# SyncE's list of an attention group in another order: queries' operands first, context a group further ahead, mask and x in turn, writes last

## The chip, the cores and the metric

The kernel runs on all 8 cores of one Trainium2 chip, one launch, no exchange between the cores. The metric is the device time in microseconds of the slowest core. A core has TensorE (matmuls), VectorE, ScalarE, GpSimd and SyncE; SyncE computes nothing here, it issues every DMA of the kernel, one after the other, onto one queue that 16 DMA engines serve.

## The reference, cut to what matters

```
x = x + tanh(g_xattn) * attention(layernorm(x), ctx, ctx)     # 16 heads of 8, linear position bias, mask, softmax with 1 + sum
x = x + tanh(g_ffn) * ffn(layernorm(x))                       # batch norm over all tokens, product keys, 8 heads, top 8 of 1024 experts

Q = (query @ W_q.T) ; K = (keys @ W_k.T) ; V = (values @ W_v.T)          # keys = values = ctx
scores = einsum('bhqd,bhkd->bhqk', Q, K) * scale - slope_h * (query_pos - key_pos)
scores = where(mask == 0, -inf, scores)
e = exp(scores - max(scores)); attn = e / (1 + sum(e))
out = einsum('bhqk,bhkd->bhqd', attn, V) @ W_o.T
```

There are 128 sequences of 64 queries and 64 keys, of width 128. The batch norm of the second half needs the mean and variance over all 8192 tokens, so every core computes the attention of all sequences; the second half is divided, 1024 tokens to a core.

## The kernel before

The 8192 tokens lie in 64 tiles of 128 tokens (two sequences each). Four tiles make a group, so there are 16 groups, numbered 0 to 15; the attention runs as a software pipeline over steps of one tile (`step(k)`, four steps to a group), written out by hand on each engine. Of a tile, TensorE makes the scores (mask term L932, products L938), VectorE the maxima (L1310) and the differences (L1281), ScalarE the exponentials (L783), TensorE transposes them (L948), ScalarE copies them out of PSUM (L778), and TensorE multiplies with the values (L963). Two groups ahead the projections of queries and keys are made: ScalarE writes their upper half in float16 (`q_high` L705, `k_high`), GpSimd the rest (`q_low`, `k_low`) into one pair of tiles, QHL and KHL, of which there is one each.

Queries and keys then need another layout, heads apart on the partitions. They get it through DRAM: `q_to_dram(g)` (L375) and `k_to_dram(g)` (L380) write QHL and KHL to `q_d` and `k_d`, 256 KB each; `q_operands(g)` reads them back in six loads (L404), `k_operands(g)` in six (L390) and one for the key positions (L395). `q_high` of the next group may overwrite QHL only when `q_wr`, the landing of the write, has come; `scores` of a group wait for all 13 loads (`qk_in`).

SyncE's list is one loop over the groups (L446 to L463). Beside the operands and the writes it holds `load_ctx` (L370, 256 KB, the context of a group, split by ScalarE in `c_high`, L700, and GpSimd in `c_low`), `load_mask` (L366, 512 KB for two groups) and `load_x` (L361, 512 KB for two groups, whose statistics VectorE takes in L1164). SyncE takes its list strictly in order; where an entry waits for a semaphore, everything behind it waits.

After the attention come the batch norm, the choice of experts and their products, in which SyncE has nothing to do until the stores at the end.

Of the kernel before, what the change touches and what calls it, by code (L numbers as in the profile page):

```python
# [16 lines left out]
T = B * S // P  # L17
# [8 lines left out]
XPIECE = 8  # L26
# [4 lines left out]
G4 = 4  # L31
NG = T // G4
# [42 lines left out]
def wait(eng, sem, value):  # L75

    if value > 0:
        eng.wait_ge(sem, value)


def steps(eng, body, n):
    for i in range(n):
        body(i, i // 2, i % 2)
# [28 lines left out]
def gated_block(nc, x, ctx_T, kpos, mask_T, g_x, g_f, wq_T, wk_T, wv_T, wo_T, gamma, beta, w_ffn, keys_T,  # L112
# [10 lines left out]
    with es:  # L123
# [3 lines left out]
        def sem(name):  # L127
            return es.enter_context(nc.semaphore(name))
# [150 lines left out]
        mask_ok, scores_ok, max_ok, shifted, probs = (sem(n) for n in ("mask_ok", "scores_ok", "max_ok", "shifted", "probs"))  # L279
# [78 lines left out]
        @block.sync  # L358
        def _(sp):
            def load_x(n):  # L360
                sp.dma_start(X[:, XPIECE * n:XPIECE * n + XPIECE, :],  # L361
                             x_t[:, XPIECE * n:XPIECE * n + XPIECE, :]).then_inc(in_x[n], 16)

            def load_mask(n):
                wait(sp, mask_ok, XPIECE // G4 * (n - MASK_SLOTS + 1))
                sp.dma_start(maskI[:, n % MASK_SLOTS], mask_T[:, XPIECE * n:XPIECE * n + XPIECE, :]).then_inc(in_m[n], 16)  # L366

            def load_ctx(g):
                wait(sp, c_sb, g - 1)
                sp.dma_start(cT[g % 2], ctx_T[g]).then_inc(ctx_in[g % 2], 16)  # L370

            def q_to_dram(g):
                wait(sp, qk_in[g % 2], 16 * QK_DMAS * (g // 2))
                wait(sp, q_sb, g + 1)
                sp.dma_start(q_d[g % 2], QHL).then_inc(q_wr, 16)  # L375

            def k_to_dram(g):
                wait(sp, qk_in[g % 2], 16 * QK_DMAS * (g // 2))
                wait(sp, k_sb, g + 1)
                sp.dma_start(k_d[g % 2], KHL).then_inc(k_wr, 16)  # L380

            def k_operands(g, batches=(0, 1)):
                par = g % 2
                wait(sp, scores_ok, G4 * (g - 1))
                wait(sp, k_wr, 16 * (g + 1))
                for c in batches:
                    for part, of_k in enumerate((0, 1, 0)):
                        sp.dma_start(Kp[par][4 * c + part:P:8].rearrange("p g t s -> p g (t s)"),  # L390
                                     k_d[par, :, of_k, G4 * S * c:G4 * S * (c + 1)].rearrange("(g r) t -> r g t", g=HG)
                                     ).then_inc(qk_in[par], 16)
                if 1 in batches:

                    sp.dma_start(Kp[par][3:P:4].rearrange("p g t s -> p g (t s)"),  # L395
                                 kpos_d.rearrange("j a c t -> (j a c) t")[:, G4 * g * S:G4 * (g + 1) * S].unsqueeze(1)
                                 .broadcast_to([P // 4, HG, G4 * S])).then_inc(qk_in[par], 16)

            def q_operands(g):
                par = g % 2  # L400
                wait(sp, q_wr, 16 * (g + 1))
                for c in range(2):
                    for part, of_q in enumerate((0, 0, 1)):
                        sp.dma_start(Qp[par][4 * c + part:P:8, :, c].rearrange("p g s t -> p g (s t)"),  # L404
                                     q_d[par, :, of_q, G4 * S * c:G4 * S * (c + 1)].rearrange("(g r) t -> r g t", g=HG)
                                     ).then_inc(qk_in[par], 16)

            def slopes_to_q(par):
                for c in range(2):
                    sp.dma_start(Qp[par][4 * c + 3:P:8, :, c].rearrange("p g s t -> p g (s t)"),  # L410
                                 slope_h).then_inc(slopes_in, 16)

            sp.dma_start(posI, kpos).then_inc(in_pos, 16)
            load_x(0)
            sp.dma_start(WkT, wk_T).then_inc(in_wk, 16)
            load_ctx(0)
            for w_sb, w in ((WqT, wq_T), (WvT, wv_T), (WoT, wo_T)):
                sp.dma_start(w_sb, w).then_inc(in_w, 16)
            sp.dma_start(slope_f, slope_rows).then_inc(in_slope, 16)
            load_x(1)  # L420
            load_ctx(1)
            sp.dma_start(gates[:, 0:1], g_x.unsqueeze(0).broadcast_to([P, 1])).then_inc(in_g, 16)
            sp.dma_start(gates[:, 1:2], g_f.unsqueeze(0).broadcast_to([P, 1])).then_inc(in_g, 16)
            sp.dma_start(bn[:, 0:1], gamma.unsqueeze(1)).then_inc(in_g, 16)
            sp.dma_start(bn[:, 1:2], beta.unsqueeze(1)).then_inc(in_g, 16)
            load_mask(0)
            sp.wait_ge(pos_ok, 1)
            for part in range(2):
                sp.dma_start(kpos_d[:, part].rearrange("j c (i k) -> (c i) j k", k=S),
                             pos_parts[:, part].unsqueeze(1).broadcast_to([P, P // 16, S])).then_inc(pos_out, 16)  # L430
            k_to_dram(0)
            sp.wait_ge(slope_ok, 1)
            sp.wait_ge(zeros, 2)
            slopes_to_q(0)
            sp.wait_ge(pos_out, 32)
            k_operands(0, (0,))
            k_operands(0, (1,))
            q_to_dram(0)
            load_ctx(2)
            slopes_to_q(1)  # L440
            q_operands(0)
            k_to_dram(1)
            q_to_dram(1)
            load_x(2)
            load_mask(1)
            for g in range(NG):  # L446
                if g + 3 < NG:
                    load_ctx(g + 3)
                if g + 1 < NG:
                    k_operands(g + 1)  # L450
                    q_operands(g + 1)
                if g + 2 < NG:
                    q_to_dram(g + 2)
                    k_to_dram(g + 2)
                if g % 2 == 0:
                    if g // 2 + 2 < T // XPIECE:
                        load_mask(g // 2 + 2)
                    if g // 2 + 3 < T // XPIECE:
                        load_x(g // 2 + 3)
                if g == NG - 2:  # L460
                    sp.dma_start(wfn, w_ffn.rearrange("(m p) d -> p m d", p=P)).then_inc(in_f, 16)
                    sp.dma_start(keyT, keys_T).then_inc(in_f, 16)
                    sp.dma_start(kinT, key_in_T).then_inc(in_e, 16)  # L463
                    sp.dma_start(kout, key_out.rearrange("(p l) d -> p l d", l=LO)).then_inc(in_e, 16)

            def store(p, j, par):

                wait(sp, y_ok, p + 1)
                sp.dma_start(out_t[:, bass.ds(2 * p, 2), :], yb[par]).then_inc(y_out[par], 16)

            steps(sp, store, OWN // 2)
            for par in range(2):
                sp.wait_ge(y_out[par], 16 * OWN // 4)
# [1096 lines left out]
```

## Time and profile before

| | us |
|---|---|
| the three runs | 435.83, 436.76, 443.44 |
| their median | 436.76 |
| the profiled execution | 434.41 |
| span of its slowest core (core 3) | 432.6 |
| spans of the 8 cores | 423.2 to 432.6 |

Busy shares of core 3 over the span: TensorE 80%, VectorE 84%, ScalarE 60%, GpSimd 49%; the 16 DMA engines move 39.4 MB on SyncE's queue. The attention takes about the first 286 us, the second half of the layer the rest. All rows are of one profiled execution, on core 3 where nothing else is said; times are microseconds from the start of the span. A row of a timeline gives the start, the duration, the engine (SPq is SyncE's issue of a DMA), the line, the operation and the tiles (out<-in); in brackets stands the idle time of the engine before it and what ended it. The landing of a DMA is counted from the start of its issue.

### The profile page before, as it was taken

The numbers are of one execution on the slowest core, as the hardware profiler recorded it, in microseconds if no ns is written. First come the engines' busy times: TensorE is split into PE (matmuls) and PEld (weight loads), VectorE is DVE, ScalarE is ACT, GpSimd is POOL, SyncE is SP. The second block draws the span as 40 slices with busy tenths as digits, with TensorE's granted clock in tenths as the row PEclk, the third lists the DMA queues.
The fourth block names the chain that finished last, engine by engine and source line by source line (L and its number), as shares of the span: only waits on it lengthen the run. The fifth ranks groups of instructions, "written<-read, shape, count | busy, mean of one in ns | idle before, by whom it ended". The sixth has DMA issues, their size and how long they took to land.

```text
span 432.6 us, 14740 instructions; the slowest of 8 cores (423.2 to 432.6 us)
## 1 busy us (share of the span) xinstructions
PE 345.8 (80%) x5782; PEld 282.5 (65%) x5782; DVE 363.2 (84%) x1131; ACT 259.1 (60%) x533; POOL 211.1 (49%) x394
## 2 busy tenths in 40 slices
PE   0554999989999989999999989989985032659985
PEld 0222787777787777787888878778552032548885
DVE  5453888897998988999999889966699999999962
ACT  2243888979978968988998886653544101312110
POOL 5850545956978856866786663322114634100000
PEclk9999999999999999999999999996898565657669
DMA  5637575573464383483554253700000000000000
GB/s 140 169 98 184 145 173 146 103 184 115 120 182 134 102 194 115 119 199 117 155 129 115 89 119 82 228 2 2 0 1 2 0 2 2 2 3 3 15 14 26
DMA packets 54485, 40.32 MB, mean 93 GB/s; under 512 B 7440, under 2 KB 46352, under 8 KB 54416
## 3 DMA queue, kind: packets, MB, share of 16 engines
q1 hardware_dynamic: 54416, 39.38, 34.7%
q8 instruction: 46, 0.75, 0.8%
q14 instruction: 23, 0.19, 0.2%
HBM read 29.92 MB, written 9.18 MB: 90 GB/s over the span
## 4 chain that ended last, share of the span: by engine, by line
PE 33%; DVE 28%; DMA 11%; issue 8%; ACT 8%; POOL 7%; SPq 5%; DVEq 0%; POOLq 0%; ACTq 0%
PE PS L963 7%; PE PS L948 6%; DMA AR<-in_ctx_T 6%; DVE A L1379 5%; DVE AR L1454 5%; PE PS L890 3%; DVE AR L1441 3%; PE PS L932 3%; DVE AR L1310 2%; PE PS L938 2%; PE PS L1132 2%; POOL AR L526 2%; DVE AR L1281 2%; SPq L404 2%; DVE AR L1405 2%
## 5 line engine op out<-in xcount | busy, mean ns | idle before, releaser
L1310 DVE TENSOR_REDUCE AR<-PS 128x16 f32<-128x1024 f32 x64 | 78.0, 1218 | 27.9 <-PE PS L938 27.9
L778 ACT ACTIVATE AR<-PS 128x512 f32<-128x512 f32 x128 | 69.8, 600 | 30.5 <-PE PS L948 30.0
L1281 DVE TENSOR_TENSOR AR<-PS,AR 128x512 f32<-128x512 f32 x128 | 82.1, 683 | 1.2
L783 ACT ACTIVATE AR<-AR 128x512 f32<-128x512 f32 x128 | 74.2, 639 | 0.0
L963 PE MATMUL PS<-AR 128*64 128x18 f32 x2048 | 71.3, 212 | 0.0
L948 PE MATMUL PS<-idf,AR 128*128 128x128 f32 x512 | 70.0, 280 | 0.0
L963 PEld LDWEIGHTS PS<-AR 128*64 128x64 f32 x2048 | 64.9, 138 | 4.0
L948 PEld LDWEIGHTS PS<-idf,AR 128*128 128x128 f32 x512 | 56.3, 142 | 1.5
L526 POOL TENSOR_SCALAR AR<-X,ln_mean,ln_rstd 128x128 f32<-128x128 f32 x112 | 48.7, 450 | 1.6
L498 POOL TENSOR_SCALAR ln_var<-ln_in 128x8 f32<-128x8 f32 (+1 forms) x18 | 3.7, 207 | 72.9 <-DVE ln_in L1164 72.9
L1379 DVE TENSOR_TENSOR A<-AR,iota 128x4096 f16<-128x4096 f16 x16 | 36.9, 2309 | 0.0
L932 PE MATMUL PS<-masked,AR 64*128 64x512 bf16 x128 | 27.7, 393 | 11.1 <-DMA AR<-q_d 10.4
L867 ACT ACTIVATE AR<-PS 128x512 f16<-128x512 f32 x16 | 9.4, 595 | 41.3 <-PE PS L1113 41.3
L938 PEld LDWEIGHTS PS<-AR 64*128 64x128 f16 x1024 | 28.1, 113 | 6.5 <-issue 0.5
L1081 PE MATMUL PS<-idh,planes 128*128 128x128 f16 x80 | 8.4, 303 | 28.3 <-POOL planes L654 17.5
L932 PEld LDWEIGHTS PS<-masked,AR 64*128 64x128 bf16 x128 | 6.7, 93 | 35.7 <-issue 21.1
L938 PE MATMUL PS<-AR 64*128 64x64 f16 x1024 | 29.0, 195 | 0.0
L547 POOL TENSOR_TENSOR A<-AR,A 128x512 f16<-128x512 f32 x13 | 15.2, 1168 | 26.6 <-ACT AR L701 26.6
L1113 PEld LDWEIGHTS PS<-AR,A 64*128 64x128 f16 x1024 | 18.6, 114 | 14.1 <-DVE A L1379 12.1
L1113 PE MATMUL PS<-AR,A 64*128 64x16 f16 x1024 | 19.9, 176 | 9.6 <-DVE AR L1493 8.3
L1081 PEld LDWEIGHTS PS<-idh,planes 128*128 128x128 f16 x80 | 8.0, 145 | 29.4 <-POOL planes L654 18.3
L509 POOL TENSOR_TENSOR ln_pow<-ln_var,minus_half 128x8 f32<-128x8 f32 (+1 forms) x18 | 26.8, 1491 | 0.0
(143 smaller groups left out, 740.8 us busy)
## 6 DMA issues: line engine op xcount, KB each, us to landing
AR<-k_d SPq DMA_DIRECT2D x96, 64.0 KB, 3.2
AR<-q_d SPq DMA_DIRECT2D x96, 64.0 KB, 3.3
X<-in_x SPq DMA_DIRECT2D x8, 512.0 KB, 8.0
AR<-in_ctx_T SPq DMA_DIRECT2D x16, 256.0 KB, 5.7
AR<-in_mask_T SPq DMA_DIRECT2D x8, 512.0 KB, 6.0
k_d<-AR SPq DMA_DIRECT2D x16, 256.0 KB, 2.5
q_d<-AR SPq DMA_DIRECT2D x16, 256.0 KB, 3.0
AR<-kpos_d SPq DMA_DIRECT2D x16, 128.0 KB, 4.2
```

What stands on the lines that cost most here:

```text
L509: pool.tensor_tensor(y, var, minus_half.broadcast_to(list(var.shape)), ALU.pow).then_inc(ln_step, 1)
L526: pool.tensor_scalar(dst[:, t, :], X[:, G4 * g + t, :], ln_mean[:, n % 2, i:i + 1], ln_rstd[:, n % 2, i:i + 1], ALU.add, ALU.mult).then_in ...
L778: act.activation(e_sb[:, 512 * n:512 * n + 512], PS[:, 5 + n, :], ACT.Copy).then_inc(e_T_sb, 1)
L783: act.activation(e[:, 512 * n:512 * n + 512], e[:, 512 * n:512 * n + 512], ACT.Exp, scale=1.0 / SCORE).then_inc(probs, 1)
L932: pe.matmul(PS[:, 3 + n, :].rearrange("p (h k) -> p h k", k=S), mb[par][r, t], masked[r, r].unsqueeze(1).broadcast_to([64, HG, S]), start= ...
L938: last = pe.matmul(PS[:, 3 + n, S * h:S * h + S], Qp[par][r, h].rearrange("p c s t -> p (c s) t")[:, :, t], Kp[par][r, h, t], start=False, ...
L948: last = pe.transpose(PS[:, 5 + n, c * P:c * P + P], E[i % 2][:, 2 * p:2 * p + 2, :].rearrange("p h k -> p (h k)"), idf)
L963: last = pe.matmul(PS[64 * c:64 * c + 64, tail_bank(i // 2), at + 18 * p:at + 18 * p + 18], ET[i % 2][:, p, 64 * c:64 * c + 64], Vt[g % VB ...
L1113: last = pe.matmul(PS[:, 2 * (n % RING) + a, 2 * LO * t:2 * LO * t + 2 * LO], A[r, n % A_SLOTS, u, :, k], Bm[p % 2].rearrange("p u c l k - ...
L1281: dve.tensor_tensor(E[i % 2][:, hs, :], PS[:, 3 + n, :].rearrange("p (h k) -> p h k", k=S), rows(smax[:, hs], S), ALU.subtract).then_inc(s ...
L1310: dve.tensor_reduce(smax, PS[:, 3:5, :].rearrange("p b (h k) -> p (b h) k", k=S), AX.X, ALU.max).then_inc(max_ok, 1)
L1379: dve.tensor_tensor(A[:, n % A_SLOTS], of_unit(hi16[:, p], gi).unsqueeze(2).broadcast_to(shape), iota.unsqueeze(1).broadcast_to(shape), AL ...
```

## The change

Inside the loop of SyncE the order changes. An iteration g now begins with the queries' operands of group g + 1, then the keys'; behind them comes the context of group g + 4 (it was g + 3, at the head of the iteration; the context of group 3 is now loaded ahead of the loop); then, in even iterations, the mask and, in odd ones, x (both were loaded in even ones); and last the writes of queries and keys of group g + 2. `q_operands` gets the wait for the scores that `k_operands` has, since it now comes first.

```
             def q_operands(g):
                 par = g % 2
+                wait(sp, scores_ok, G4 * (g - 1))
                 wait(sp, q_wr, 16 * (g + 1))
...
             load_mask(1)
+            load_ctx(3)
             for g in range(NG):
-                if g + 3 < NG:
-                    load_ctx(g + 3)
                 if g + 1 < NG:
+                    q_operands(g + 1)
                     k_operands(g + 1)
-                    q_operands(g + 1)
+                if g + 4 < NG:
+                    load_ctx(g + 4)
+                if g % 2 == 0 and g // 2 + 2 < T // XPIECE:
+                    load_mask(g // 2 + 2)
+                if g % 2 == 1 and g // 2 + 3 < T // XPIECE:
+                    load_x(g // 2 + 3)
                 if g + 2 < NG:
                     q_to_dram(g + 2)
                     k_to_dram(g + 2)
-                if g % 2 == 0:
-                    if g // 2 + 2 < T // XPIECE:
-                        load_mask(g // 2 + 2)
-                    if g // 2 + 3 < T // XPIECE:
-                        load_x(g // 2 + 3)
```

On SyncE, from the loads of group 2's operands on (before), the list reads as follows; the first row is the keys' operands, with the semaphores that an entry waits for in brackets. AR is the working area in SBUF, in_ctx_T, in_mask_T and in_x are the inputs.

```order
L390 DMA AR<-k_d 16x8x256 [waits k_wr,scores_ok]
L390 DMA AR<-k_d 16x8x256 x5
L395 DMA AR<-kpos_d 32x8x256
L404 DMA AR<-q_d 16x8x256 [waits q_wr]
L404 DMA AR<-q_d 16x8x256 x5
L375 DMA q_d<-AR 128x1024 [waits q_sb,qk_in1]
L380 DMA k_d<-AR 128x1024 [waits k_sb,qk_in1]
L370 DMA AR<-in_ctx_T 128x512 [waits c_sb]
```

In the changed kernel the same iteration, which is an odd one, reads so (its lines are one further down from L401 on):

```order
L405 DMA AR<-q_d 16x8x256 [waits q_wr,scores_ok]
L405 DMA AR<-q_d 16x8x256 x5
L390 DMA AR<-k_d 16x8x256 [waits k_wr,scores_ok]
L390 DMA AR<-k_d 16x8x256 x5
L395 DMA AR<-kpos_d 32x8x256
L370 DMA AR<-in_ctx_T 128x512 [waits c_sb]
L361 DMA X<-in_x 128x8x128
L375 DMA q_d<-AR 128x1024 [waits q_sb,qk_in1]
L380 DMA k_d<-AR 128x1024 [waits k_sb,qk_in1]
```

The queries' six loads moved ahead of the keys' seven, and the context and an x, 768 KB, moved ahead of the two writes.

The second place is the end of an even iteration of before, from the writes to the next iteration's first operands:

```order
L375 DMA q_d<-AR 128x1024 [waits q_sb,qk_in0]
L380 DMA k_d<-AR 128x1024 [waits k_sb,qk_in0]
L366 DMA AR<-in_mask_T 128x1024 [waits mask_ok]
L361 DMA X<-in_x 128x8x128
L370 DMA AR<-in_ctx_T 128x512 [waits c_sb]
L390 DMA AR<-k_d 16x8x256 [waits k_wr,scores_ok]
```

In the changed kernel the same stretch, from the context on:

```order
L370 DMA AR<-in_ctx_T 128x512 [waits c_sb]
L366 DMA AR<-in_mask_T 128x1024 [waits mask_ok]
L375 DMA q_d<-AR 128x1024 [waits q_sb,qk_in0]
L380 DMA k_d<-AR 128x1024 [waits k_sb,qk_in0]
L405 DMA AR<-q_d 16x8x256 [waits q_wr,scores_ok]
```

Mask, x and context stood between the writes and the next operands; now nothing does, and the context and the mask stand ahead of the writes.

## Rows read from the trace of the kernel before

**Rows 1.** Busy time by stretch: window, length, engines' busy us (instructions), clock, DMA, GB/s.
```profile
53.80:243.10 189.30, 183.01 (x3293) 151.71 (x3292) 171.05 (x295) 167.32 (x351) 135.87 (x225) 1.00 0.54 140
```

**Rows 2.** Timeline of TensorE: first mask matmul of groups 7, 8 and 9.
```profile
149.57 0.39 PE L932 MATMUL PS<-masked,AR 64*128 64x512 bf16 x2
...
167.06 0.39 PE L932 MATMUL PS<-masked,AR 64*128 64x512 bf16 x2
...
182.26 0.39 PE L932 MATMUL PS<-masked,AR 64*128 64x512 bf16 x2
```

**Rows 3.** Waits from 53 to 243 us: us in total, times, longest.
```profile
ACT A L700 <- DMA AR<-in_ctx_T: 6.0, 4, 2.3
...
SPq L78 <- DMA k_d<-AR: 13.5, 12, 2.5
```

**Rows 4.** Waits of TensorE from 243 to 286 us.
```profile
PE PS L932 <- DMA AR<-q_d: 2.5, 2, 1.7
```

**Rows 5.** Timeline of SyncE around group 7.
```profile
148.99 0.33 SPq L380 DMA_DIRECT2D k_d<-AR  x1
149.37 0.42 SPq L366 DMA_DIRECT2D AR<-in_mask_T  x1
149.84 0.44 SPq L361 DMA_DIRECT2D X<-in_x  x1
150.32 0.58 SPq L370 DMA_DIRECT2D AR<-in_ctx_T  x1
...
163.17 0.38 SPq L375 DMA_DIRECT2D q_d<-AR  x1
```

**Rows 6.** DMA issues of 148.99 to 150.32: count, KB, us to landing.
```profile
k_d<-AR SPq DMA_DIRECT2D x1, 256.0 KB, 2.7
AR<-in_mask_T SPq DMA_DIRECT2D x1, 512.0 KB, 6.6
X<-in_x SPq DMA_DIRECT2D x1, 512.0 KB, 8.6
AR<-in_ctx_T SPq DMA_DIRECT2D x1, 256.0 KB, 9.2
```

**Rows 7.** Timeline of SyncE: keys' operands of group 11, queue almost empty.
```profile
200.27 3.68 SPq L390 DMA_DIRECT2D AR<-k_d  x6
```

**Rows 8.** DMA issues at 204.0 us, the positions behind those six loads.
```profile
AR<-kpos_d SPq DMA_DIRECT2D x1, 128.0 KB, 3.6
```

**Rows 9.** Timeline of SyncE around group 9.
```profile
181.69 0.33 SPq L380 DMA_DIRECT2D k_d<-AR  x1
182.07 0.42 SPq L366 DMA_DIRECT2D AR<-in_mask_T  x1
```

**Rows 10.** DMA issues of these two.
```profile
k_d<-AR SPq DMA_DIRECT2D x1, 256.0 KB, 2.1
AR<-in_mask_T SPq DMA_DIRECT2D x1, 512.0 KB, 4.4
```

**Rows 11.** Last queries' operand of group 8, its landing; queries' write at 163.17.
```profile
L404 SPq DMA_DIRECT2D AR<-q_d x1: 1095/1095/1095, 161.8 to 161.8; - x1
DMA to landing us min/median/max: 2.8/2.8/2.8
...
q_d<-AR SPq DMA_DIRECT2D x1, 256.0 KB, 2.1
```

**Rows 12.** Timeline of ScalarE: core 3 (first row), then core 5, groups 10 and 11.
```profile
167.99 0.60 ACT L705 ACTIVATE AR<-PS 128x512 f16<-128x512 f32 x1
...
193.77 1.09 ACT L778 ACTIVATE AR<-PS 128x512 f32<-128x512 f32 x2 [1.33 <-PE PS L948]
...
205.33 0.60 ACT L705 ACTIVATE AR<-PS 128x512 f16<-128x512 f32 x1 [1.02 <-DMA q_d<-AR]
...
209.25 1.09 ACT L778 ACTIVATE AR<-PS 128x512 f32<-128x512 f32 x2 [0.56 <-PE PS L948]
```

**Rows 13.** Cores of the profiled execution: span and mean granted clock.
```profile
core 2: 430.5 us, clock 0.885
```

## Prediction

> **What bounds the kernel now.** I read first the stages: in the stretch 53.80 to 243.10 us, which holds groups 1 to 12 of the attention, TensorE has 183.01 of 189.30 us under some matmul, at full clock [rows 1]. That does not make TensorE the limit: a group's matmuls wait in turn for the maxima, the exponentials and the transposes, so the next thing to read is how regular the groups are. The starts of three groups (the first mask matmul, L932) stand at 149.57, 167.06 and 182.26 [rows 2]: one group took 17.49 us and the next 15.20. With nothing late a group takes 15.20, and twelve of them 182.4; the stretch took 189.3, so 6.9 us are stalls. The reader is to see that the engines' loop costs nothing extra here, and that the 6.9 us come from somewhere else.
>
> The waits say from where: ScalarE waited 6.0 us, four times, longest 2.3, at L700 (c_high, the upper half of the next keys' context) for the context load [rows 3]. After that stretch, in groups 13 to 15, TensorE itself waited 2.5 us in two pieces, the longer 1.7, for the last queries' operands [rows 4].
>
> SyncE's list shows why. Around group 7 the write of the keys goes out at 148.99, then the mask, x and the context at 149.37, 149.84 and 150.32 [rows 5]; they land 2.7, 6.6, 8.6 and 9.2 us after their issue [rows 6], so at 151.7, 156.0, 158.4 and 159.5. The context comes last in line, behind a megabyte, and c_high wants it about 7 us into the group. Its 9.2 us are the 2.3 us stall.
>
> **The change, part by part.** *Context a group further ahead.* The load now goes out at the end of an iteration's operands, about 9 us into a group, and c_high wants it about 7 us into the next one: some 13 us for a load that took 9.2 at its worst here [rows 6]. The 6.0 us of rows 3 go. Its own wait (c_sb) is for the difference of a group earlier, done before the keys' write that SyncE has already waited for, so it holds nothing up.
>
> *Queries' operands first.* Before, k_operands opened an iteration and waited for the keys' write to land: 13.5 us of SyncE's time in twelve waits, 1.1 each [rows 3]. Now the queries' six loads go out as soon as the queries' write has landed, and the keys' write lands beneath them. The new wait on scores_ok is the one that k_operands had, for a group whose scores end some 4 us before. In groups 13 and 14, where neither mask nor x is in line, the operands start about 1.7 and 0.7 us sooner, which takes 2.4 of the 2.5 us of rows 4. Gains together: 6.0 + 2.4 = 8.4 us.
>
> *x or mask in turn, and later.* The mask is wanted three groups on and x in the middle of the next group; x, sent 9 us into a group, has some 13 us against the 8.6 of rows 6. I cost this at nothing; if x were later than that, VectorE's statistics (L1164) would stop, and the scores' maxima behind them.
>
> *The writes last: what the change costs.* The queries' write used to leave with only operands ahead of it in the queue. Now a context and a mask or an x (768 KB) go out ahead of it. Two things wait for its landing: the next q_high on ScalarE (L705, which overwrites the tile being written), and the next iteration's first operand load. That makes a loop through the queue, whose length I sum from rows. Operands: six issues in 3.68 us [rows 7], 0.05 to the next six, again 3.68 and 0.05, then the positions' load, which lands 3.6 after its issue [rows 8]: 11.06. The context behind other loads: 159.5 - 158.4 = 1.1 [rows 5, 6]. The mask: from the keys' write landed to the mask landed, 156.0 - 151.7 = 4.3 in one iteration [rows 5, 6], and 186.5 - 183.8 = 2.7 in another (181.69 + 2.1, 182.07 + 4.4) [rows 9, 10]; the mean is 3.5. x: 158.4 - 156.0 = 2.5 [rows 5, 6], scaled down as the mask was, 1.6; mean 2.05. The queries' write: issued at 163.17, landed 2.1 later at 165.3, when the last operands had landed at 161.8 + 2.8 = 164.6 [rows 5, 11]: 0.7. So an iteration with a mask takes 11.06 + 1.1 + 3.5 + 0.7 = 16.4 us, one with x 11.06 + 1.1 + 2.05 + 0.7 = 14.9. The mean is 15.65, against a group's 15.20: the write slides by 0.45 us a group over eleven groups, 5.0 us.
>
> Not all of that is paid. In the regular case q_high starts at 167.99, 0.93 after its group's start at 167.06 [rows 2, 12]. On core 5 it once started 1.02 us late for exactly this landing, and the idle before the next step but one fell from the usual 1.33 us to 0.56 [rows 12]: 0.77 of the 1.02 was cover. So a landing up to 1.7 us into a group is almost free, and beyond that each microsecond stops ScalarE, behind which exponentials, transposes and then the next scores stand. The first 0.8 us of the slide are therefore free and I charge 5.0 - 0.8 = 4.2. The operands themselves keep a margin: 1.7 + 11.06 = 12.8 us into a group that needs them at 15.20.
>
> A rule of the Trainium skill speaks against this part: in "DMA: Bandwidth & Descriptors", section "Queues, rings and completion order", each DMA engine takes the descriptors of one ring in the order in which they came, so a write put behind 768 KB waits its turn there. The landings of rows 6 come in the order of issue and agree with it.
>
> **Sum.** On core 3: -8.4 + 4.2 = -4.2 us of its span of 432.6. Core 2 stands at 430.5 [rows 13], and I have not followed its stalls, so another core may become the slowest; I take -4.0. The profiled execution took 434.41 us, which makes 430.4; the median of the three runs is 436.76, 2.35 above it, which makes 432.8. I forecast 431.5, between the two.
>
> **The rivals.** *All of it stays gained.* If the loop is under 15.20, the write slides nowhere. With the cheaper loads of rows 9 and 10, 11.06 + 1.1 + 2.7 + 0.7 = 15.6 with a mask and 14.5 with x give a mean of 15.0, which suffices: -8.4, 426.0 from the profiled execution, 428.4 from the median. For it: the mask's dear 4.3 us were measured with x and a context right behind it, a denser burst than the new one; against it: nothing in the rows says that the density was the reason. Chance 0.17. The same page, section "Anatomy of one DMA", would side with it: it gives a transfer 2.0 us fixed and its bytes at 436 GB/s, an estimate of 1.2 us for a mask or an x; the rows show 2.5 to 4.3, slower than that.
>
> *The slide eats the gain.* With the dearer prices alone the loop takes 11.06 + 1.1 + 4.3 + 0.7 = 17.2 with a mask and 15.4 with x, mean 16.3: 1.1 a group, 11.3 us after the free 0.8, so +2.9 against the gain of 8.4. The lower half of this case is no change: 434 to 439. For it: the dear prices were measured in a regular iteration of the slowest core, and the operands' 3.68 us are the quickest issue. Against it: the operands now open on an almost empty queue. Chance 0.25.
>
> *Slower.* One mechanism: ScalarE stops in front of q_high in every group, because x costs what the dearest mask does, 4.3, in addition: 17.2 in all eleven iterations, a slide of 2.0 a group, 21 us after the cover; -8.4 + 21 = +13, near 448. It decides as soon as the queries' write lands more than 1.7 us into a group again and again. Against it: an x of 2.5 or less in the rows. Chance 0.07.
>
> The forecast itself (-2 to -7) keeps 0.51.
>
> **How the numbers follow.** The predicted time is that of the likeliest case. Below 426.5 lies the smaller half of the first rival, above 438.5 the upper end of the second and the third: about 0.2 together, so the range is 426.5 to 438.5. About 2% is what a measurement of this kernel can tell from no change, 8.7 us: faster than 428.0 is nearly the first rival alone, 0.17; slower than 445.5 the third and a tail of the second, 0.07; the rest, 0.76, is within 2%.
>
> **What would show it.** Right: no wait of L700 for the context from group 1 on; the operand waits of groups 13 to 15 gone or under 0.5 us; group starts 15.2 apart after x and some tenths more after a mask; q_high (L705) waiting for the queries' write in several groups, 3 to 6 us in all of which most is paid. Wrong, to the better: L705 never waits. Wrong, to the worse: L705 waits 1 us or more in most groups, and L932 then waits for the keys' operands, now the last to land. A wait of L1164 for x would mean that the later x has cost something after all.

## The result and the profile after

| | before | after |
|---|---|---|
| median of ten runs, us | 437.42 | 471.40 |
| ratio, 95% interval | | 1.0761 [1.0713, 1.0809] |
| profiled execution, us | 434.41 | 473.71 |
| span of core 3, us | 432.6 | 451.6 |
| core 3: up to the start of group 1 | 53.8 | 48.3 |
| groups 1 to 11 | 174.1 | 198.9 |
| groups 12 to 14 | 44.9 | 43.7 |
| the rest | 159.8 | 160.7 |
| mean group of 1 to 11, all cores | 15.66 | 18.19 |

The changed kernel is slower by 34 us; the forecast was 431.5 with a range up to 438.5. Some executions of either kernel are some per cent longer, often with half the cores at a lower clock, as cores 4 to 7 are in the profiled one after, so I read core 3, as before, or cores 0 to 3, and the ratios and the experiments' times leave such executions out. The stretches of the table are cut at the first mask matmul of groups 1, 12 and 15. Core 3 loses 24.8 us in groups 1 to 11, of which a group 1 that starts 5.5 us earlier gives some back. On cores 0 to 3 a group there takes 18.11 us where it took 15.78; over eleven groups that is 25.6 us, as much as the mean span of these four grew (25.5, from 430.7 to 456.2). Some 8 of the 34 us these four cores do not show.

Busy time by stretch of core 3 after the change, groups 1 to 11 (columns as in [rows 1]):

```profile
48.30:247.20 198.90, 180.90 (x3020) 148.96 (x3021) 159.18 (x272) 154.59 (x322) 125.71 (x206) 0.92 0.44 124
```

The instructions are the same, but TensorE now stands idle for 18.0 of 198.9 us, and the granted clock in the stretch, 1.00 in [rows 1], is 0.92. The waits of the same stretch say what for (us in total, times, longest; L706, L779, L933 and L964 are one line further down than before):

```profile
ACT AR L706 <- DMA q_d<-AR: 29.6, 11, 4.1
...
PE PS L933 <- DMA AR<-kpos_d: 9.3, 7, 2.3
PE PS L964 <- ACT AR L779: 8.6, 8, 2.3
```

and those of SyncE's queue:

```profile
SPq L78 <- DMA q_d<-AR: 52.2, 11, 5.9
```

The context wait of [rows 3] is gone, and no instruction of any core waits for mask, x or context after group 1. In its place q_high (L706) stops ScalarE in every one of the eleven groups, 2.7 us each, until the queries' write has landed; TensorE waits for ScalarE's copies of the transposed exponentials behind it (L779) and for the last operand, the positions. SyncE itself waits 4.7 us in each group for that write.

One turn of the loop, SyncE's timeline around group 8 (columns as in [rows 5]):

```profile
177.88 4.55 SPq L405 DMA_DIRECT2D AR<-q_d  x6
182.53 3.87 SPq L390 DMA_DIRECT2D AR<-k_d  x6
186.44 0.61 SPq L395 DMA_DIRECT2D AR<-kpos_d  x1
187.09 1.34 SPq L370 DMA_DIRECT2D AR<-in_ctx_T  x1
188.47 0.43 SPq L366 DMA_DIRECT2D AR<-in_mask_T  x1
189.00 0.37 SPq L375 DMA_DIRECT2D q_d<-AR  x1
...
196.50 0.55 SPq L405 DMA_DIRECT2D AR<-q_d  x1
```

The landings of four of these (count, KB, us from issue to landing):

```profile
AR<-kpos_d SPq DMA_DIRECT2D x1, 128.0 KB, 7.4
...
AR<-in_ctx_T SPq DMA_DIRECT2D x1, 256.0 KB, 7.4
...
AR<-in_mask_T SPq DMA_DIRECT2D x1, 512.0 KB, 7.3
...
q_d<-AR SPq DMA_DIRECT2D x1, 256.0 KB, 7.4
```

So from 177.88 to 196.50 the loop takes 18.62 us: 8.56 until the positions are issued, 7.4 until they land (193.84), 0.65 more for the context (194.49), 1.28 for the mask (195.77), 0.63 for the write (196.4), and 0.1 to the next issue. The prediction's sum for an iteration with a mask was 16.4, with 3.6 for the positions. TensorE and ScalarE in the same group (timelines, idle time before in brackets):

```profile
193.90 0.39 PE L933 MATMUL PS<-masked,AR 64*128 64x512 bf16 x2 [1.06 <-DMA AR<-kpos_d]
```

```profile
196.52 0.60 ACT L706 ACTIVATE AR<-PS 128x512 f16<-128x512 f32 x1 [2.74 <-DMA q_d<-AR]
```

The scores start when the positions have landed, and q_high when the write has.

### The profile page after: what moved, and what is told of

Same layout as the page of the kernel before. It is cut to its first block, busy times and chain, and to the rows that moved or that the text cites. A ratio compares the mean times of both kernels' runs of the same rounds, so it can differ in the third digit from the quotient of the medians.

```text
span 471.9 us, 14754 instructions; the slowest of 8 cores (451.6 to 471.9 us)
## 1 busy us (share of the span) xinstructions
PE 378.5 (80%) x5782; PEld 309.6 (66%) x5782; DVE 367.7 (78%) x1131; ACT 260.9 (55%) x533; POOL 211.8 (45%) x394
## 4 chain that ended last, share of the span: by engine, by line
PE 28%; DMA 23%; DVE 20%; SPq 16%; issue 6%; ACT 3%; POOL 2%; DVEq 0%; ACTq 0%; POOLq 0%
DMA q_d<-AR 15%; PE PS L949 7%; PE PS L964 7%; SPq L390 7%; SPq L405 6%; DVE A L1380 5%; DVE AR L1455 4%; DMA AR<-in_ctx_T 4%; DMA AR<-kpos_d 3%; DVE AR L1442 2%; PE PS L1133 2%; PE PS L933 2%; DVE AR L1406 2%; DVE AR L1494 2%; PE PS L939 1%
## 5 line engine op out<-in xcount | busy, mean ns | idle before, releaser
L1311 DVE TENSOR_REDUCE AR<-PS 128x16 f32<-128x1024 f32 x64 | 78.2, 1222 | 52.0 <-PE PS L939 51.8
L779 ACT ACTIVATE AR<-PS 128x512 f32<-128x512 f32 x128 | 70.4, 600 | 40.0 <-PE PS L949 39.8
L964 PE MATMUL PS<-AR 128*64 128x18 f32 x2048 | 79.3, 222 | 3.8 <-ACT AR L779 3.6
L949 PE MATMUL PS<-idf,AR 128*128 128x128 f32 x512 | 82.3, 313 | 0.0
L964 PEld LDWEIGHTS PS<-AR 128*64 128x64 f32 x2048 | 72.8, 152 | 9.1 <-ACT AR L779 4.6
L949 PEld LDWEIGHTS PS<-idf,AR 128*128 128x128 f32 x512 | 66.4, 159 | 1.6
L933 PE MATMUL PS<-masked,AR 64*128 64x512 bf16 x128 | 28.5, 431 | 19.9 <-DMA AR<-kpos_d 13.0
L706 ACT ACTIVATE AR<-PS 128x512 f16<-128x512 f32 x32 | 19.0, 594 | 41.6 <-DMA q_d<-AR 33.9
L933 PEld LDWEIGHTS PS<-masked,AR 64*128 64x128 bf16 x128 | 6.6, 94 | 46.1 <-DMA AR<-kpos_d 21.8
L868 ACT ACTIVATE AR<-PS 128x512 f16<-128x512 f32 x16 | 9.4, 596 | 40.8 <-PE PS L1114 40.8
L899 PE MATMUL PS<-A 128*128 128x512 f16 x48 | 18.1, 501 | 14.4 <-DVE A L1252 11.4
L1114 PEld LDWEIGHTS PS<-AR,A 64*128 64x128 f16 x1024 | 18.6, 114 | 15.4 <-DVE A L1380 13.1
```

What stands on the lines that cost most here:

```text
L779: act.activation(e_sb[:, 512 * n:512 * n + 512], PS[:, 5 + n, :], ACT.Copy).then_inc(e_T_sb, 1)
L933: pe.matmul(PS[:, 3 + n, :].rearrange("p (h k) -> p h k", k=S), mb[par][r, t], masked[r, r].unsqueeze(1).broadcast_to([64, HG, S]), start= ...
L949: last = pe.transpose(PS[:, 5 + n, c * P:c * P + P], E[i % 2][:, 2 * p:2 * p + 2, :].rearrange("p h k -> p (h k)"), idf)
L964: last = pe.matmul(PS[64 * c:64 * c + 64, tail_bank(i // 2), at + 18 * p:at + 18 * p + 18], ET[i % 2][:, p, 64 * c:64 * c + 64], Vt[g % VB ...
L1114: last = pe.matmul(PS[:, 2 * (n % RING) + a, 2 * LO * t:2 * LO * t + 2 * LO], A[r, n % A_SLOTS, u, :, k], Bm[p % 2].rearrange("p u c l k - ...
L1311: dve.tensor_reduce(smax, PS[:, 3:5, :].rearrange("p b (h k) -> p (b h) k", k=S), AX.X, ALU.max).then_inc(max_ok, 1)
```

## The experiments

Three questions were open: which part of the list costs the time, why the positions' load takes 7.4 us where a row of before had 3.6 [rows 8], and where the 8.4 us went that the waits of before promised. Times are medians, and ratios are to the kernel before, which ran beside each; "bulk" are the loads of context, mask and x; "landing" is the median time of the positions' load from issue to landing over all cores and groups 1 to 11 (before 4.2, after 6.7), "group" the mean length of groups 1 to 11 over all cores.

**Writes ahead of the bulk loads** (the changed list, with the two writes back where they were):

```
                     k_operands(g + 1)
+                if g + 2 < NG:
+                    q_to_dram(g + 2)
+                    k_to_dram(g + 2)
                 if g + 4 < NG:
                     load_ctx(g + 4)
...
-                if g + 2 < NG:
-                    q_to_dram(g + 2)
-                    k_to_dram(g + 2)
```

> The changed kernel with the two writes put back ahead of the context, mask and x of the same iteration; queries' operands first and the context a group further ahead stay. Theory K (the time goes into a loop through the queue: operands, then a positions load that lands about 7 us after its issue because bulk loads stand right behind it, then the bulk loads, then the queries' write, then the next operands): the write no longer stands behind the bulk, the waits of L706 for the queries' write fall from about 29 us on core 3 to under 3, groups return to 15.2 to 15.8 us, time 428 to 436, ratio 0.98 to 1.00 to the kernel before. Theory W (the loop of the prediction, loads dear by themselves, positions not): the same here, since the loads leave the loop. Theory P (the positions' load is slow whenever it is the last of the operands): it still lands 6 to 7 us after its issue with a write behind it, the write waits for it, groups of 16 to 16.5 us, time 445 to 452.

433.40, ratio 0.9971 [0.9902, 1.0039]; group 15.49, landing 4.6. The whole loss is undone, so it needs the bulk ahead of the writes, against theory P (445 to 452). But with context, queries' operands and x all as in the change, nothing of the 8.4 us shows either: groups 1 to 11 gain 1.9 us in the mean of the cores (15.66 to 15.49 a group), and groups 12 to 14 give back 1.4 (44.2 to 45.6).

**Positions ahead of the other operands** (the changed list, but the positions' load, which depends on no write, taken out of `k_operands`):

```
                 if g + 1 < NG:
+                    positions(g + 1)
                     q_operands(g + 1)
                     k_operands(g + 1)
```

> The changed kernel with the positions' load of a group ahead of its queries' operands, so that six loads of keys are the last ahead of the bulk. Theory K: whatever stands last ahead of the bulk lands late, so the last keys' operands now land 5 us or more after their issue instead of about 3, the loop keeps its length, time 462 to 472. Theory P: the slow load is out of the way and lands under the queries' operands, the last keys' operands land 3 us after their issue, the loop is 3 us shorter (about 15 us), time 432 to 445. Theory W: the positions cost 3.6 either way and one issue of 0.6 goes ahead, time as the changed kernel within 1%.

437.51 (the other of its two executions took 448.34), group 16.08. The bulk still stands ahead of the writes, and most of the loss is gone all the same, in the range of theory P and against K and W. The landing is still 5.3, but it now lies beneath the issue of twelve operands.

**Bulk only after the operands have landed:**

```
+                if g + 1 < NG:
+                    wait(sp, qk_in[(g + 1) % 2], 16 * QK_DMAS * ((g + 1) // 2 + 1))
                 if g + 4 < NG:
                     load_ctx(g + 4)
```

> The changed kernel with one more wait: SyncE issues the context, mask or x only when the 13 operands of the group have landed; order unchanged, writes still last. Theory K: with no bulk behind them the positions land about 4 us after their issue (7 now), the bulk then takes some 4 us of its own, so the loop is 7.5 + 4 + 4 + 0.7 = 16.3 instead of 17.8 us, time 452 to 462. Theory P: the positions still need 6 to 7 us and the bulk's own landing comes on top, loop 19 us, time 480 to 490. Theory W: the positions stay as they were and the wait adds the latency of a lone load, about 2 us an iteration: 480 to 495.

483.71, ratio 1.1136 [1.1027, 1.1244]; group 19.38. The landing falls to 4.4, so the bulk beside the positions does slow them. But SyncE pays it twice over (waits of its queue, core 3):

```profile
SPq L370 <- DMA AR<-kpos_d: 51.7, 12, 5.6
SPq L78 <- DMA q_d<-AR: 49.6, 14, 5.0
```

Bulk that waits no longer moves beside the positions, and then stands in the loop in full: around 207 us on core 3 the context took 2.7 us and the mask 2.3 more. Theories P and W had the time and not the landing, theory K the landing and not the time (452 to 462); after these three runs none of them stands alone.

**Two tiles for the queries**, so that q_high need not wait for the last write:

```
-        QHL = carve([P, 2, GT], F16)
+        QHL = [carve([P, 2, GT], F16) for _ in range(2)]
...
-                wait(act, q_wr, 16 * g)
+                wait(act, q_wr, 16 * (g - 1))
```

> The changed kernel with two tiles QHL instead of one, so that ScalarE's q_high need not wait for the write of the group just before; the next operands still wait for that write. If ScalarE's stop in L706 is what the loss is (about 28 us of waits on core 3): these waits go and the time with them, 440 to 448. If the loop from operands over the bulk to the write and the next operands sets the pace by itself: L706's waits go, the scores (L933) wait for operands in their place, groups stay at 17.5 to 18.2 us, time 460 to 471.

467.05 (the other of its two executions took 468.34), group 17.96. ScalarE's wait is gone, the time is not. The waits of TensorE on core 3, 48 to 250 us (its L934 is L933 of the changed kernel):

```profile
PE PS L934 <- DMA AR<-kpos_d: 23.3, 10, 4.3
```

Where it was 9.3 us, TensorE now waits 23.3 us for the positions: ScalarE's stop was a symptom; the loop write, operands, positions, bulk, write is what sets the pace.

**Other sources for the positions' load.** Per group it reads 32 rows, of each one piece of 512 bytes, eight times over (`broadcast_to`); the rows lie 8 KB apart. The next three runs replace its source, with the same shape and size in SBUF, in the changed list; all three leave out the right positions, and only their times count. First 256 different pieces of the keys' buffer:

```
-                                 kpos_d.rearrange("j a c t -> (j a c) t")[:, G4 * g * S:G4 * (g + 1) * S].unsqueeze(1)
-                                 .broadcast_to([P // 4, HG, G4 * S])).then_inc(qk_in[par], 16)
+                                 k_d[par, :, :, 0:G4 * S].rearrange("(g r) a t -> (r a) g t", g=HG)).then_inc(qk_in[par], 16)
```

> The changed kernel in which the positions' load reads, in the same shape and place (32 partitions, 8 x 512 B each), 256 different pieces of the keys' buffer instead of 32 rows of positions eight times each. It leaves out the positions (every head gets keys in their place). Theory R (the load is slow because each row of DRAM is read eight times over): it lands 4 to 5 us after its issue instead of 6 to 7.5, the loop shrinks by 2 to 3 us, time 435 to 452. Theory Q (it is slow for its place, a 128 KB transfer in small pieces with 768 KB right behind it): it lands as before at 6 to 7.5 us, time 464 to 473.

436.59, ratio 1.0019 [0.9974, 1.0064]; landing 3.0, group 16.37. With bulk, order, bytes and packets unchanged the loss is gone. Two things differ: nothing is read twice, and it is another buffer, with other distances. So, second, the positions' own buffer, eight neighbouring pieces of each row instead of one piece eight times (the text below says that its rows lie 16 KB apart; they lie 8 KB apart, 64 x 64 elements of 2 bytes):

```
+                                 [:, min(G4 * g, T - HG * G4) * S:(min(G4 * g, T - HG * G4) + HG * G4) * S]
+                                 .rearrange("r (g t) -> r g t", g=HG)).then_inc(qk_in[par], 16)
```

> The changed kernel in which the positions' load reads eight neighbouring pieces of each of the 32 rows of the positions' buffer instead of one piece eight times: same buffer, same rows 16 KB apart, same shape and place, nothing read twice. It leaves out the right positions (each head gets another group's). Theory R (reading one piece eight times is what makes it slow): it lands 3 to 4.5 us after its issue, as in the run with the keys' buffer, 433 to 442 us. Theory S (the buffer or the distance of its rows makes it slow): 6 to 7.5 us, 462 to 473 us.

434.55, ratio 0.9964 [0.9916, 1.0012]; landing 3.1, group 16.15. So the buffer is not the cause. But a second thing changed with the repetition: eight neighbouring pieces are 4 KB in one. DMA packets of core 3 over the whole span, first the changed kernel, then this run:

```profile
DMA packets 54485, 40.32 MB, mean 89 GB/s; under 512 B 7440, under 2 KB 46352, under 8 KB 54416
```

```profile
DMA packets 50901, 40.32 MB, mean 94 GB/s; under 512 B 7440, under 2 KB 42256, under 8 KB 50832
```

Under 2 KB there are 4096 packets fewer, 256 for each of the 16 loads, and in all 3584 fewer: a load moves in 32 packets of 4 KB instead of 256 of 512 bytes. This run therefore does not tell the repetition from the size of the packets. Third, repetition in another buffer, one piece of 32 rows of the keys' buffer, 2 KB apart, eight times:

```
+                                 k_d[par, 0:P // 4, 0, 0:G4 * S].unsqueeze(1)
                                  .broadcast_to([P // 4, HG, G4 * S])).then_inc(qk_in[par], 16)
```

> The opposite: the changed kernel whose positions' load reads one piece of 32 rows of the keys' buffer, eight times each. It leaves out the positions. Theory R: as slow as the positions were, 6 to 7.5 us to landing, 462 to 473 us. Theory S: 3 to 4.5 us to landing, 433 to 442 us.

438.84, ratio 1.0074 [1.0022, 1.0126]; landing 3.3, group 16.23; its packets are those of the changed kernel. Repetition alone is not the cause, against theory R. What was left is the distance of 8 KB, with the repetition or without it, and that can be tried on the kernel itself by moving the rows apart.

**Position rows 8.5 KB apart**, otherwise the changed kernel (the table is written by four stores instead of two):

```
-    kpos_d = nc.dram_tensor("kpos_d", (P // 16, 2, 2, T * S), F16, kind="Internal").ap()
+    kpos_d = nc.dram_tensor("kpos_d", (P // 16, 2, 2, T * S + G4 * S), F16, kind="Internal").ap()
```

> The changed kernel with the 32 rows of the positions' buffer 8.5 KB apart instead of 8 KB (256 more elements at the end of each row, nobody reads them; written by four stores instead of two). The expectation of the run that read the positions once called the distance 16 KB; it is 8. If it takes both, one piece read eight times and rows at a power of two from each other, the positions now land 3 to 4.5 us after their issue and the time is 430 to 440. If it is the buffer or another thing about it: 6 to 7.5 us and 462 to 473.

433.83 (the other of its two executions took 440.64; the kernel before 435.11), landing 3.0, group 16.28. DMA issues of core 3 from 100 to 215 us, first the changed kernel, then this one:

```profile
AR<-kpos_d SPq DMA_DIRECT2D x6, 128.0 KB, 6.8
```

```profile
AR<-kpos_d SPq DMA_DIRECT2D x7, 128.0 KB, 2.7
```

Same order, same repetition, same bytes, same packets of the load: 4.1 us less for it, and the whole loss of the kernel is gone. (Some 3 us of that, in the mean of the cores, are a group 1 that starts at 48.7 instead of 51.8.) The sources in one table:

| source of the load | packets of a load | landing |
|---|---|---|
| positions, rows 8 KB apart, each piece eight times (the change) | 256 of 512 bytes | 6.7 |
| positions, rows 8.5 KB apart, each piece eight times | 256 of 512 bytes | 3.0 |
| positions, rows 8 KB apart, eight neighbouring pieces once | 32 of 4 KB | 3.1 |
| keys, rows 2 KB apart, each piece eight times | 256 of 512 bytes | 3.3 |
| keys, 256 different pieces | 256 of 512 bytes | 3.0 |

**The gain by itself**, on the kernel before: the context a group further ahead, at its old place in the list.

```
             load_mask(1)
+            load_ctx(3)
             for g in range(NG):
-                if g + 3 < NG:
-                    load_ctx(g + 3)
+                if g + 4 < NG:
+                    load_ctx(g + 4)
```

> The kernel before with the context alone loaded a group further ahead, at the same place in SyncE's list. If the gains of the prediction's sum are real, the 6.0 us of L700's waits on core 3 go: ratio 0.985 to 0.995, 431 to 434. If the wait only moves on to the operands, which land within 1 us of their need in many groups: ratio 0.995 to 1.005.

436.18, ratio 1.0063 [1.0002, 1.0124]; group 15.46. On core 3 groups 1 to 11 do what was forecast: they average 15.24 where they took 15.83, 6.4 us in all. But groups 12 to 14 give 3.6 of them back (48.5 where they took 44.9), 2.6 of it a wait of TensorE for the queries' operands. The end is set by core 1, which had waited 0.7 us for the queries' operands after group 1 and now has (waits, 55 to 290 us):

```profile
PE PS L933 <- DMA AR<-q_d: 7.7, 5, 4.3
ACT AR L706 <- DMA q_d<-AR: 5.8, 3, 3.7
```

No core waits for the context in that stretch, and the kernel is not faster: the core that ends last waits for operands instead.

**Positions first in the list of before** (`positions(g + 1)` ahead of `k_operands(g + 1)`, nothing else):

> The kernel before, with the positions' load alone moved to the head of the operands, issued while SyncE waits for the keys' write. If the operands' lateness is what before still pays, the waits of groups 13 to 15 go (groups 12 to 14 at 43.1 us instead of 43 to 46), and the operands land about 1 us earlier: ratio 0.985 to 0.997. If the context's lateness is the whole matter: 0.997 to 1.003.

436.72, ratio 1.0007 [0.9965, 1.0050]; group 15.58. The time is that of before. In groups 12 to 14 of the profiled execution the positions do seem to have held the operands up: seven of the eight cores now take 43.1 us there, the eighth 43.7, where the mean was 44.2 and core 3 took 44.9.

**Versions meant to beat both.** Positions first, then operands, writes, and the bulk last:

```
+                    positions(g + 1)
                     q_operands(g + 1)
                     k_operands(g + 1)
+                if g + 2 < NG:
+                    q_to_dram(g + 2)
+                    k_to_dram(g + 2)
                 if g + 4 < NG:
                     load_ctx(g + 4)
```

> Order of an iteration: positions, queries' operands, keys' operands, both writes, context, mask or x. If the slow positions at the tail and the bulk ahead of the writes are the two costs, both are gone: groups at 15.2 to 15.4, groups 12 to 14 at 43.1, waits of L706 under 1 us, time 422 to 430, ratio 0.970 to 0.985 to the kernel before. If the bulk behind the writes delays the next operands as before: groups 15.5 or more, ratio 0.985 to 1.00.

429.49, ratio 0.9889 [0.9835, 0.9943]; group 15.28, and 15.20 to 15.24 on six of the eight cores: those run without a stall that counts. The groups came out as expected, the ratio 0.004 above its range. The same with the bulk between the writes of queries and keys:

```
+                if g + 2 < NG:
+                    q_to_dram(g + 2)
                 if g + 4 < NG:
                     load_ctx(g + 4)
...
                 if g + 2 < NG:
-                    q_to_dram(g + 2)
                     k_to_dram(g + 2)
```

> Order of an iteration: positions, queries' operands, keys' operands, the queries' write, context, mask or x, the keys' write. The bulk moves while SyncE waits for the keys' lower half, so the queries' write is not behind it and the next queries' operands have less of it ahead than with the loads last. Groups at 15.2 to 15.3, time 421 to 428, ratio 0.965 to 0.982. Rival: the keys' write now lands behind the bulk, 2 to 3 us later, and the keys' operands wait for it: groups 15.6 or more, ratio 0.99 to 1.01.

428.21, ratio 0.9852 [0.9788, 0.9916]; group 15.36. This ratio too missed its range, 0.965 to 0.982, and the two lists cannot be told apart. Then the first of the two (bulk last) with position rows 8.5 KB apart, and the kernel before with that alone:

> Positions first, writes ahead of the context, mask and x, and the padded rows: with the positions quick there is less in front of the queries' operands. Groups at 15.2, 12 to 14 at 43.1, time 423 to 430, ratio 0.970 to 0.988. If the order alone has already hidden the positions, the padding adds nothing to the 0.989 of the same order without it.

424.70, ratio 0.9771 [0.9657, 0.9885]; group 15.28. It has the lowest ratio, but its interval overlaps those of the two lists without it, and the group is as long as without it.

> The kernel before with the padded rows alone. There the positions stand between the keys' and the queries' operands and take 4.2 us to land in the median. If their slow landing was part of the operands' lateness: about 1 us earlier operands, ratio 0.985 to 0.995. If it lies beside the issue of the queries' operands: 0.995 to 1.005.

429.89, ratio 0.9883 [0.9789, 0.9977]; group 15.69, landing 3.3. The groups did not get shorter: the mean span fell by 4.0 (428.7 to 424.7) since group 1 starts 4.2 earlier in the mean (52.0 to 47.8) and groups 12 to 14 take 1.1 less, of which the other stretches give back 1.3. The four stores are not needed for such a start: in the three runs with another source, which keep the two, group 1 starts at 48.4 to 49.3, against 51.8 in the changed kernel. That leaves the quicker load, which was not tried for the first groups alone. Of these four versions none is shown to be faster by 2%, since each interval reaches above 0.98.

## Why the prediction was wrong, step by step

- *Context a group further ahead, 6.0 us.* Its wait went, and alone it shortened groups 1 to 11 of core 3 by 6.4 us. As a term for the kernel it failed: groups 12 to 14 gave 3.6 back, and "Core 2 stands at 430.5 ... I take -4.0" charged 0.2 us for seven cores whose stalls I had not followed, of which core 1 then set the end.
- *Queries' operands first, 2.4 of 2.5 us in groups 13 to 15 [rows 4].* In part: groups 12 to 14 take 1.2 us less on core 3, but over cores 0 to 3 they take about what they took (44.5). In the changed list with quick positions they take 43.1 on every core, 1.8 us less on core 3; seven cores took the same 43.1 in the list of before with the positions first, so the positions had a part in the wait that I had put down to the order of queries and keys. What is left of it on core 3 from 247 to 291 us:

```profile
PE PS L933 <- DMA AR<-kpos_d: 0.6, 1, 0.6
```

- *x or mask later, at nothing.* As forecast: after group 1 VectorE waits for no x.
- *The writes last.* The mechanism, a loop through the queue with the bulk ahead of the write, is the one that happened, and the order of landings is that of the issues. **The step that failed is "the positions' load, which lands 3.6 after its issue [rows 8]: 11.06".** It measured 6.7 in the median (7.4 in the iteration shown). I had taken it from a place where 64 KB operands stood behind the load; the change put 768 KB behind it. The trace of before already had 3.3 to 7.4 on that core, median 4.2, and I gave the term no range.
- *The other terms of that sum.* The twelve operands took 8.5 instead of 7.46, the context and the mask 0.65 and 1.28 instead of 1.1 and 3.5. Behind the quick positions of the padded kernel the medians are 1.2 and 1.9, so part of their transfer seems to have passed while the slow positions were awaited. The write's 0.7 was right (0.63). So for the iteration shown 16.36 + 3.8 for the positions + 1.1 for the issue - 0.45 for the context - 2.2 for the mask = 18.6, measured 18.62. With the medians of all cores (8.5 for the issue, 6.7, 0.68, 1.28 for a mask or 1.48 for an x, 0.65 for the write, 0.1 to the next issue) the same sum gives 17.9 and 18.1; cores 0 to 3 measured 18.11, 2.9 us a group above 15.20 instead of 0.45, 32 over eleven.
- *With a load as quick as forecast*, the padded kernel (3.0), the groups took 16.28 and the kernel 433.83, against 435.11 before: my 15.65 was still 0.6 short, 7 us over eleven groups, and the forecast gain would have been no change. That time lies inside the range, near the lower end of the rival "the slide eats the gain".
- *The cheap bulk.* The first rival, all of it gained, rested on a mask of 2.7 and an x of 1.6. In the changed kernel they took 1.28 and 1.48 in the median, which was worth nothing behind a load that kept the queue. Behind the quick positions of the padded kernel they took 1.9 and 2.4. The Trainium skill ("DMA: Bandwidth & Descriptors", "Anatomy of one DMA", a section on DMAs that GpSimd issues) gives 436 GB/s behind a fixed cost, which as an estimate is 1.2 us for a mask or an x. The 1.28 comes near that, the 1.9 and 2.4 do not.
- *Slower.* The third rival is what happened: on core 3 q_high stops in every group; in the one shown the write lands 2.5 us into it (196.4 against 193.90), beyond the 1.7 us of cover. It had 0.07 since I looked for its price in x alone ("x costs what the dearest mask does"); it came from the positions, and larger. The signs that were named for it, L706 at 1 us or more in most groups and L933 waiting for the last operands, are the ones seen.

What stays open: why the load is slow with its rows 8 KB apart, and whether the repetition is needed for it. No run reads at 8 KB in packets of 512 bytes without repetition, none looks into the memory, and for repeated reads no other distance than 2, 8 and 8.5 KB was tried.

## What to carry to other kernels

When a list of DMAs is reordered, write out the loop that it closes (write, read back, next write) and price each link with what will stand behind it in the new order; give the dearest link the whole spread that the trace shows of it, since an error of 3 us in a loop is paid in every turn. Put loads that depend on nothing in the loop at its head, and bulk behind the writes that close it. A wait removed on the slowest core is a gain only after the other cores' waits have been read too.

## What the runs showed of the hardware

A load of 128 KB that reads 32 pieces of 512 bytes eight times each, with its rows 8 KB apart, landed after 6.7 us with bulk loads behind it and after 4.4 us without; with its rows 8.5 KB apart and the bulk behind it, it landed after 3.0 us. Repetition by itself does not make it slow (3.3 us with rows 2 KB apart). Whether the distance does by itself is not shown, since the run without repetition at 8 KB (3.1) moved larger packets.

The clock differed too. With 18.0 us of TensorE idle in groups 1 to 11 of core 3 it was granted at 0.92 in the mean instead of 1.00, and the same matmuls were busy for 180.9 us instead of 167.8. From 181.3 to 184.7 us, for one, it stood at 0.50, the lower of its two levels (1.2 and 2.4 GHz); in the 8.5 us ahead of that TensorE had been busy for 5.3. Idle time in total does not set it alone: with two tiles for the queries core 3 had 23.0 us idle at 0.96, with the bulk after the landing 27.2 at 0.86. Of the 24.8 us that these groups lost, 13.1 are the longer busy time and 11.7 idle time. That the clock made them longer is not shown: the iteration above adds up from DMAs alone. The stretch of groups 1 to 11 before:

```profile
53.80:227.90 174.10, 167.81 (x3018) 139.01 (x3017) 157.29 (x272) 153.51 (x322) 124.69 (x206) 1.00 0.55 142
```
